# A third field's rows by one-hot matmuls in float32r, in a DeepFM forward pass

**Trace summary.** How to read it: one execution, slowest core, us unless ns; L and a number is a source line. 1 busy time by engine, 2 the same in 40 slices (tenths; PEclk the granted TensorE clock), 3 DMA queues, 4 the chain that set the end, 5 groups by cost and what they waited for, 6 DMA issues and landing times.

```text
span 506.1 us, 12543 instructions
## 1 busy us (share of the span) xinstructions
PE 404.1 (80%) x4935; PEld 361.5 (71%) x4935; DVE 372.9 (74%) x726; ACT 196.1 (39%) x419; POOL 373.3 (74%) x395
## 2 busy tenths in 40 slices
PE   0748828859798797979979796997979779797885
PEld 0247718649797795969969695885969669696775
DVE  3989929859596895959779595985959689595602
ACT  0747526423434234333333433243343423533433
POOL 5787777777777777777777777777777777777771
PEclk9976957959999898998979999898999979899898
DMA  8951311213112111111111112121211111111110
GB/s 234 340 132 25 101 14 13 26 14 23 18 15 25 13 24 13 21 16 14 24 14 24 13 18 19 14 24 14 24 13 16 22 13 13 14 14 16 13 16 5
DMA packets 21167, 18.03 MB, mean 36 GB/s; under 512 B 8380, under 2 KB 18988, under 8 KB 21020
## 3 DMA queue, kind: packets, MB, share of 16 engines
q0 software_dynamic: 12512, 6.63, 13.0%
q1 hardware_dynamic: 8492, 11.12, 8.5%
q10 hardware_dynamic: 144, 0.01, 0.0%
HBM read 17.73 MB, written 0.01 MB: 35 GB/s over the span
## 4 chain that ended last, share of the span: by engine, by line
POOL 72%; issue 24%; PE 1%; DMA 1%; POOLq 0%; DVE 0%; ACT 0%
POOL rows L321 72%; PE pw L659 1%; DMA rows<-in_table,fslot 0%; DMA findex<-in_field_index 0%; POOLq L79 0%; PE pt L732 0%; PE pf L732 0%; POOLq L330 0%; PE pt L738 0%; ACT h L880 0%; PE pt L652 0%; DVE scaled L512 0%; POOLq L333 0%; DVE fslot L357 0%; DVE fslot L353 0%
## 5 line engine op out<-in xcount | busy, mean ns | idle before, releaser
L321 POOL DMA_INDIRECT rows<-in_table,fslot x391 | 373.1, 954 | 122.2 <-issue 118.9
L639 PE MATMUL pf<-own_part,q_hot 128*128 128x264 bf16 x975 | 130.0, 296 | 0.0
L776 ACT ACTIVATE weight<-pw 128x784 f32<-128x784 f32 x128 | 98.6, 827 | 64.2 <-PE pw L609 63.8
L639 PEld LDWEIGHTS pf<-own_part,q_hot 128*128 128x128 bf16 x975 | 101.2, 105 | 21.1 <-issue 0.2
L688 PE MATMUL pt<-xt,w_sb 128*128 128x128 f32 x840 | 100.7, 282 | 1.9 <-ACT xt L820 1.9
L688 PEld LDWEIGHTS pt<-xt,w_sb 128*128 128x128 f32 x840 | 99.5, 199 | 3.2 <-ACT xt L820 2.8
L412 DVE TENSOR_TENSOR lo_hot<-lo,beside 120x2048 bf16<-120x2048 bf16 x64 | 77.6, 1213 | 0.0
L488 DVE TENSOR_TENSOR scaled<-rows,beside 128x832 f32<-128x832 f32 x15 | 15.3, 1022 | 83.5 <-DMA rows<-in_table,fslot 83.4
L609 PE MATMUL pw<-hi_part,lo_hot 120*128 120x98 bf16 x1024 | 59.7, 211 | 16.5 <-DVE hi_part L415 9.1
L679 PE MATMUL pt<-ident,scaled 128*128 128x128 f32 (+1 forms) x105 | 21.6, 367 | 62.6 <-DVE weighted L490 62.6
L609 PEld LDWEIGHTS pw<-hi_part,lo_hot 120*128 120x128 bf16 x1024 | 52.9, 100 | 23.8 <-issue 17.5
(11 more groups left out here) (97 smaller groups left out, 281.9 us busy)
## 6 DMA issues: line engine op xcount, KB each, us to landing
rows<-in_table,fslot POOLq DMA_INDIRECT x391, 2.4
piece<-in_own_table SPq DMA_DIRECT2D x4, 660.0 KB, 7.0
orow<-in_own_index SPq DMA_DIRECT2D x13, 128.0 KB
w_sb<-in_w SPq DMA_DIRECT2D x1, 1536.0 KB
weight<-in_video_t SPq DMA_DIRECT2D x1, 1024.0 KB, 8.1
piece<-in_own_table SPq DMA_DIRECT2D x2, 396.0 KB, 3.3
ttable<-in_title_table SPq DMA_DIRECT2D x1, 784.0 KB, 8.8
w_sb<-in_w SPq DMA_DIRECT2D x1, 512.0 KB
```

The source lines that it names most:

```text
L321: pool.indirect_dma_start(out=rows[s][:, f, :], out_offset=None, in_=table, in_offset=bass.IndirectOffsetOnAxis(ap=fslot[s][:, f:f + 1], a ...
L639: last = nc.tensor.matmul(pcand, q_hot[k][:, j, :], own_part[k][part][:, j, :], start=(j == 0 and part == 0), stop=(j == JS - 1 and part = ...
L776: nc.scalar.activation(weight[:, :, first_item:first_item + 2 * n].rearrange("p h (b i) -> p b h i", i=n), pw[:, 2 * half:2 * half + 2, 0: ...
```

**Starting point.**

- median of 3 runs: 507.21 us (506.64 to 507.53)
- profiled execution: 507.88 us, span 506.1 us
- busy: PE / DVE / ACT / POOL: 404.1 / 372.9 / 196.1 / 373.3 us
- granted TensorE clock, mean: 0.915

**Reference program.**

```python
# B = 2048, F = 26 fields, V = 12500 rows each, E = 32, L = 20 words, VT = 6250
idx = Xi[:, :, 0]
fm_first_order = first_tables[f_idx, idx] * Xv
emb = second_tables[f_idx, idx] * Xv[:, :, None]
sum_emb = sum(emb, axis=1)
fm_second_order = 0.5 * (sum_emb * sum_emb - sum(emb * emb, axis=1))
title_emb = sum(title_table[title_feature] * title_value[:, :, None], axis=1)
video_emb = video_feature @ video_W.T + video_b
deep_emb = concatenate([emb.reshape(B, F * E), title_emb, video_emb], axis=1)
x = relu(deep_emb @ W1 + b1)          # 896 -> 512
x = relu(x @ W2 + b2)                 # 512 -> 256
total = sum(fm_first_order, 1) + sum(fm_second_order, 1) + sum(x, 1) + bias[0]
```

**Modification.** A third field (23) is looked up by one-hot matmuls from tile 3 on. Each table stands in SBUF as two float32r parts; a group has 14 candidates (462 numbers), so that there are 7 blocks, and 14 matmuls a field. The groups are now rows that are 896 apart. The slots of all gathers are worked out at the start for tiles 1 to 15 together, and so are the groups' numbers, which go through DRAM; the loop only copies or loads them. The one-hots are float32r and have two buffers for three fields. The third field's matmuls follow the second layer. Some buffers are shared or loaded tile by tile, and the scratch of the dynamic DMAs is set to 4096.

```diff
-OWN = 2
+OWN = 3
...
-CAND = 8
-C_BITS = CAND.bit_length() - 1
-VP = -(-V // CAND) * CAND
+CAND = BANK // EA - 1
 JS = -(-V // (CAND * P))
+QS = JS * P
+C_MULT, C_BITS = 147, 10
 CW = CAND * EA
-PJ = 5
+PJ = 2
 PIECES = [(k, j, min(j + PJ, JS)) for k in range(OWN) for j in range(0, JS, PJ)]
 SLOTS = 2
-A_STAGES = [range(0, 7), range(7, JS)]
+FIRST_PIECES = 2
+PER_TILE = (len(PIECES) - FIRST_PIECES) // 2
+A_STAGES = [range(0, 3), range(3, JS)]
...
-        own_part = [[sb(f"own_part{k}_{part}", [P, JS, CW], bf16) for part in range(PARTS)] for k in range(OWN)]
-        orow = [sb(f"orow{s}", [P, OWN, P], i32) for s in range(2)]
-        oneg = sb("oneg", [P, OWN, P])
-        osum = sb("osum", [P, OWN, P])
-        oclamped = sb("oclamped", [P, OWN, P], i32)
-        oq = sb("oq", [P, OWN, P], i32)
-        q_row = sb("q_row", [P, OWN, P], f16)
-        q_of = sb("q_of", [P, JS, 2], f16)
-        q_hot = [sb(f"q_hot{k}", [P, JS, P], bf16) for k in range(OWN)]
+        own_high = [sb(f"own_high{k}", [P, JS, CW], f32r) for k in range(OWN)]
+        own_rest = [sb(f"own_rest{k}", [P, JS, CW], f32r) for k in range(OWN)]
+        q_row = [sb(f"q_row{s}", [P, OWN, P], f16) for s in range(2)]
+        q_of = sb("q_of", [P, JS])
+        q_hot = [sb(f"q_hot{i}", [P, JS, P], f32r) for i in range(2)]
+        own_c = sb("own_c", [P, TILES, OWN], i32)
...
+            reload_words(2, 0)
+            sp.wait_ge(q_step, 7)
+            sp.dma_start(q_rows[0, :, :], own_q[:]).then_inc(q_written, 16)
+            sp.wait_ge(q_written, 16)
+            load_q(FIRST, 1)
+            load_q(FIRST + 1, 0)
...
+            def first_slots():
+                fi, neg = findex[:, 0, :], fneg[:, 0, :]
+                nc.vector.tensor_scalar(neg, fi, 0, V, ALU.is_lt, ALU.mult).then_inc(index_step, 1)
+                dve.wait_ge(index_step, 1)
+                nc.vector.tensor_tensor(fslot[0][:], neg, fi, ALU.add).then_inc(index_step, 1)
+                dve.wait_ge(index_step, 2)
+                nc.vector.tensor_scalar(neg, fslot[0][:], 0, V - 1, ALU.max, ALU.min).then_inc(index_step, 1)
+                dve.wait_ge(index_step, 3)
+                nc.vector.tensor_tensor(fslot[0][:], neg, fbase[:], ALU.add).then_inc(index_ready, 1)
+            def other_slots():
+                fi, neg = findex[:, 1:TILES, :], fneg[:, 1:TILES, :]
+                own = own_c[:, 1:TILES, :]
+                base = fbase[:].unsqueeze(1).to_broadcast([P, TILES - 1, F])
+                nc.vector.tensor_scalar(neg, fi, 0, V, ALU.is_lt, ALU.mult).then_inc(slots_step, 1)
+                dve.wait_ge(slots_step, 1)
+                nc.vector.tensor_tensor(fi, neg, fi, ALU.add).then_inc(slots_step, 1)
+                dve.wait_ge(slots_step, 2)
+                nc.vector.tensor_scalar(neg, fi, 0, V - 1, ALU.max, ALU.min).then_inc(slots_step, 1)
+                dve.wait_ge(slots_step, 3)
+                nc.vector.tensor_tensor(fi, neg, base, ALU.add).then_inc(slots_ready, 1)
+                nc.vector.tensor_copy(own, neg[:, :, G:F]).then_inc(slots_step, 1)
+                dve.wait_ge(slots_step, 4)
+                nc.vector.tensor_scalar(own, own, LO_BITS, None, ALU.arith_shift_right).then_inc(slots_step, 1)
+                dve.wait_ge(slots_step, 5)
+                nc.vector.tensor_scalar(own, own, C_MULT, None, ALU.mult).then_inc(slots_step, 1)
+                dve.wait_ge(slots_step, 6)
+                nc.vector.tensor_scalar(own, own, C_BITS, None, ALU.arith_shift_right).then_inc(slots_ready, 1)
+                dve.wait_ge(slots_ready, 2)
             def prepare(t, s):
-                fi = findex[:, t, :]
-                if not isinstance(t, int) or t > 0:
-                    dve.wait_ge(index_ready, t)
-                nc.vector.tensor_scalar(fneg[:], fi, 0, V, ALU.is_lt, ALU.mult).then_inc(index_step, 1)
-                dve.wait_ge(index_step, 3 * t + 1)
-                nc.vector.tensor_tensor(fslot[s][:], fneg[:], fi, ALU.add).then_inc(index_step, 1)
-                dve.wait_ge(index_step, 3 * t + 2)
-                nc.vector.tensor_scalar(fneg[:], fslot[s][:], 0, V - 1, ALU.max, ALU.min).then_inc(index_step, 1)
-                dve.wait_ge(index_step, 3 * t + 3)
-                nc.vector.tensor_tensor(fslot[s][:], fneg[:], fbase[:], ALU.add).then_inc(index_ready, 1)
-                dve.wait_ge(index_ready, t + 1)
-                nc.vector.tensor_scalar(ocand[s][:], fslot[s][:, G:F], CAND - 1, None, ALU.bitwise_and)
-            def words(t):
-                index, value = tindex[:, t, :], tvalue[:, t, :]
+                nc.vector.tensor_copy(fslot[s][:], findex[:, t, :]).then_inc(index_ready, 1)
+                nc.vector.tensor_copy(ocand[s][:], own_c[:, t, :]).then_inc(cand_moved, 1)
...
-                    nc.vector.tensor_tensor(by_two(hi_hot[i]), pairs(key2, c, W), against(W),
+                    nc.vector.tensor_tensor(by_two(hi_part[c]), pairs(key2, c, W), against(W),
                                             ALU.is_equal).then_inc(hi_hot_ready, 1)
...
+            def subtract_high(n):
                 k, a, b = PIECES[n]
+                dve.wait_ge(high_ready, n + 1)
+                nc.vector.tensor_tensor(own_rest[k][:, a:b, :], piece[n % SLOTS][:, 0:b - a, :],
+                                        own_high[k][:, a:b, :], ALU.subtract).then_inc(rest_ready, 1)
...
+            def own_rows():
+                dve.wait_ge(own_row_loaded, 16)
+                nc.vector.tensor_scalar(own_neg, own_row, 0, V, ALU.is_lt, ALU.mult).then_inc(q_step, 1)
...
+                nc.vector.scalar_tensor_tensor(own_q[:], own_w, float(-QS), own_row, ALU.mult,
+                                               ALU.add).then_inc(q_step, 1)
+            def own_one_hots(t, s, k):
+                before, of = (k - 2) % OWN, t if k >= 2 else t - 1
+                if not isinstance(t, int) or of >= FIRST:
+                    dve.wait_ge(candidates_summed[before], of - FIRST + 1)
+                nc.vector.tensor_tensor(q_hot[(s + k) % 2][:], q_row[s][:, k, :].unsqueeze(1).to_broadcast([P, JS, P]),
+                                        q_of_p.unsqueeze(2).to_broadcast([P, JS, P]),
                                         ALU.is_equal).then_inc(q_hot_ready[k], 1)
...
                     fields(u, s, prepared=True)
                     one_hots(t + 1, [2])
                     look_up(t + 1, 1 - s, 0)
+                    own_one_hots(t + 1, 1 - s, 2)
                     one_hots(t + 1, [3])
-                    words(t + 2)
-                    own_rows(t + 2, s, u + s)
+                    words(t + 2, s, u + 2)
+                    look_up(t + 1, 1 - s, 1)
                     one_hots(t + 2, [0])
-                    own_one_hots(t + 2, 0)
-                    look_up(t + 1, 1 - s, 1)
+                    dve.wait_ge(q_loaded[s], 16 * (u + s))
+                    own_one_hots(t + 2, s, 0)
+                    look_up(t + 1, 1 - s, 2)
                     one_hots(t + 2, [1])
-                    own_one_hots(t + 2, 1)
+                    own_one_hots(t + 2, s, 1)
...
-            def candidates(t, k, js):
+            def candidates(t, s, k, js):
+                hot = q_hot[(s + k) % 2]
                 if js[0] == 0:
                     pe.wait_ge(q_hot_ready[k], t - FIRST + 1)
                     pe.wait_ge(picked_ready, OWN * (t - FIRST) + k + 1)
                 for j in js:
-                    for part in range(PARTS):
-                        last = nc.tensor.matmul(pcand, q_hot[k][:, j, :], own_part[k][part][:, j, :],
-                                                start=(j == 0 and part == 0), stop=(j == JS - 1 and part == PARTS - 1))
+                    nc.tensor.matmul(pcand, hot[:, j, :], own_high[k][:, j, :], start=(j == 0), stop=False)
+                    last = nc.tensor.matmul(pcand, hot[:, j, :], own_rest[k][:, j, :], start=False, stop=(j == JS - 1))
...
-                if own and not before_last:
-                    candidates(t + 1, 1, range(JS))
+                if own:
+                    candidates(t + 1, 1 - s, 1, range(JS))
...
+                if own and not before_last:
+                    candidates(t + 1, 1 - s, 2, range(JS))
...
-        "own_table": c(own.reshape(OWN, JS, P, CW).transpose(2, 0, 1, 3)),
-        "own_index": c(np.asarray(r_Xi)[:, G:, 0].T.reshape(1, OWN, B)),
+        "table": c(table.reshape(F * V, EA)),
+        "own_table": c(own.reshape(OWN, CAND, JS, P, EA).transpose(3, 0, 2, 1, 4).reshape(P, OWN, JS, CW)),
...
-    nc = bacc.Bacc("TRN2", target_bir_lowering=False, num_devices=1)
+    nc = bacc.Bacc("TRN2", target_bir_lowering=False, num_devices=1, dynamic_dma_scratch_size=4096)
```

More of the change, by code:

```diff
@@ L23 @@
 VIDEO = slice(FREST, FREST + E)
+VIDEO_OF = [slice(FREST, FREST + E), slice(FREST + E, FREST + 2 * E)]
 TITLE = slice(FREST + E, P)
@@ L32 @@
 VCHUNK = 512
+VTILES = VCHUNK // P
 BANK = 512
@@ L71, in build @@
           video_b, w1, b1, w2, b2, bias, field_base, word_constants, counting_row,
```

(211 more changed lines are left out.)

36 lines of the change are left out of this document (7 added, 29 removed).

**After the run.** The kernel now needs 3.2% less time.

The kernel after takes 490.67 us (median of 4 runs, 489.0 to 491.97) against 506.92 us before (median of 4): a ratio of 0.9677, 95% interval 0.965 to 0.9705. It is 16.2 us faster. The profiled execution took 490.87 us with a span of 489.1 us, 17.0 us less than before.

A forecast was written before the change was run, and what follows sets the result against it. GpSimd's stream of 391 gathers, 1.26 us each, was taken as the bound. Removing 13 gave 507.2 - 16.4 = 490.8 us, with a little for waits 491.5 us; range 489 to 499 us.

The forecast's parts named there:

- The sum: GpSimd's gather stream, tiles 3 to 15: 13 gathers of 1.26 us go, 507.2 - 16.4 = 490.8 us, with waits 491.5 us.
- a little for new waits: Between TensorE and VectorE, for the third field: waits may cost a little, taking 490.8 us to 491.5 us.
- a longer start: At the kernel's start, with twelve pieces of table: a lesser risk of lost time, no size given.
- The smaller scratch for dynamic DMAs: GpSimd's gathers: each might get slower from the smaller DMA scratch; a lesser risk, no size given.
- 42 float32r matmuls of 462 columns: TensorE's look-ups in a loop tile: 0.20 us each, 8.6 us a tile, against 9.1 us for the 78 before.
- At most 2.4 us a tile more: VectorE in a loop tile: one-hots and look-ups less slot arithmetic add at most 2.4 us, inside 4.3 us of idle time.
- The strongest rival: TensorE's look-ups: 0.41 us a float32r matmul, 17.4 us a tile, about 570 us in all; slower had chance 0.13.
- the allowance for waits: TensorE in a tile, under the strongest rival: its waits lift 32 us to about 35 us.

**Why the prediction was right.**

The main cause: the kernel is paced by GpSimd's stream of gathers at 1.26 us each, and the change takes 13 of 391 out of it; everything that it adds runs beside the stream. Two runs show it from both sides. With field 23 gathered again and all else of the change kept, the time went back to 507.57 us, 0.9989 of the kernel before (0.9969 to 1.0009). With the third look-up left out and the 378 gathers kept, it stayed at 490.59 us, where the changed kernel has 490.67 us (ratios to the kernel before of 0.9651 and 0.9677).

- *The sum.* The prediction took 13 gathers of 1.26 us, 16.4 us, off 507.2 us, which leaves 490.8 us, allowed a little for new waits and said 491.5 us. The medians differ by 16.2 us, and no cost of waits is seen. That the bare sum meets the median within 0.2 us is partly luck: in the profiled executions two terms that it left out nearly cancel. The gathers of the tiles 0 to 2 take 1.0 us longer (the first of tile 3 starts at 105.85 us in place of 104.81 us; the prediction named a longer start only as a risk), so that the last gather starts 15.5 us earlier, at 479.30 us in place of 494.84 us. And the end behind it is 1.5 us shorter, 9.8 us against 11.3 us: the last share of the last tile has three gathers and not four, TensorE waits 1.3 us for it and not 3.2 us, and does the share's 16 matmuls in 1.95 us and not in 3.07 us. With field 23 gathered again this end took about 11.3 us again.
- *A gather's place in the stream costs its issue.* An instruction holds GpSimd 0.95 us and the next starts 0.30 us later, though the rows land only 2.4 us after the issue: the stream doesn't wait for the data. The Trainium skill, page "Perfetto Trace Analysis", section "DMA Instruction — SWDGE (GPSIMD)", says that the end which the profiler gives for such a DMA is the end of writing its descriptors, not of moving the data; the trace agrees, with 0.95 us busy and 2.4 us to landing. So the number of gathers is what counts here; all of them move the same bytes, and no run shows what larger or smaller ones would cost. The smaller scratch for dynamic DMAs, named as a lesser risk, cost nothing that can be seen: from tile 3 on a gather starts every 1.25 us, before as after.
- *TensorE.* 42 float32r matmuls of 462 columns were put at 0.20 us each, 8.6 us a tile. At full clock the trace shows them 0.21 us apart, 8.8 us a tile, less than the 9.1 us of the 78 bf16 matmuls that they replace: one float32r column costs about what one bf16 column cost (0.117 us for 264). By the Trainium skill, "TensorE: Matmul & The Clock Gate", section "Back-to-back issue gap", whose formula is for an isolated matmul at full clock, 462 columns would take an estimated 462/2.4 + 2.5 = 195 ns; the formula doesn't speak of float32r, and the trace's 210 ns is near it. For a sustained stream the same section of the Trainium skill has some 131 ns at 512 columns, and the float32r matmuls of these traces are not that fast.
- *VectorE.* At most 2.4 us a tile more was expected. Its busy time in a loop tile rose from 23.33 us to 25.16 us (means of eleven tiles), by 1.8 us. The parts: three one-hots of 1.08 us, 3.2 us for 2.0 us; three look-ups of 0.69 + 1.00 us, 5.1 us for 2.2 us; less 2.6 us of arithmetic that left the loop, for which 0.35 us of copies came in. The wait for gathers fell by 3.2 us in the mean, from 5.6 us to 2.4 us, which is nearly all the 1.25 us of the missing gather and this work.
- *The strongest rival.* A float32r matmul of 0.41 us would, the prediction said, make TensorE the limit, at 35 us a tile and 570 us in all. With each look-up matmul done twice, 0.42 us for each pair, TensorE did become the limit, but at 33.7 us a tile and 553.6 us. The rival's 35 us were 32 us of work and 3 us for waits; the run shows 33.7 us of work and no waits, so it is the allowance for waits that was mis-sized. The real matmul takes half of the rival's price, and so the rival didn't come about.

How far this goes on: with four gathers fewer in a tile the time fell to 451.5 us and a tile to 25.6 us, with VectorE and TensorE both at 25.0 us. Of 4 x 1.25 = 5.0 us a tile the kernel could use 3.1. The stream is thus the limit for another two gathers a tile; a third would be used in part, and then VectorE and TensorE are the limit together.

**What to carry to other kernels.**

When one engine issues a steady stream and the chain of waits is nearly all that stream, price a change by the instructions that it takes out of the stream, and ask of the work that replaces them only whether it fits under the new period. Read that room from two places: the time for which the next engine waits for the stream, and the same engines' busy time at full clock; here the first gave 2.4 us a tile, the second 3.3 us (25.3 us of VectorE in a tile of 28.6 us in which TensorE's clock stayed up), and the room was 3.1 us. To prove such a cause, put the removed instructions back while keeping all that was added, and take out what was added while keeping the removal.

**What the runs showed of the hardware.**

- TensorE's slow stretches come after waits, but not after each wait. In one tile of the changed kernel it stands still for 3.72 us, until the scaling is done, and 1.5 us into the work that follows the look-up matmuls are 0.39 us apart in place of 0.21 us: the granted clock is 0.50 there, the lower of its two levels (1.2 and 2.4 GHz). The windows of that tile (PE busy us and count, granted clock, DMA share, GB/s):

```profile
252.00:253.30 1.30, 1.29 (x10) 1.00 0.10 13
253.40:256.40 3.00, 3.00 (x12) 0.50 0.17 16
256.80:262.50 5.70, 5.70 (x55) 1.00 0.24 27
262.50:280.00 17.50, 16.05 (x219) 1.00 0.15 18
```

- In the tile before that one TensorE waited 2.11 us and its clock stayed at 1.00; in the tile behind it a wait of 2.26 us went with slow work again. What decides between the two is not shown. The tile before and that tile, with the columns of all engines as above:

```profile
222.20:250.80 28.60, 24.91 (x289) 22.76 (x289) 25.29 (x41) 11.47 (x26) 21.59 (x24) 1.00 0.15 19
250.80:279.70 28.90, 26.54 (x289) 24.15 (x289) 25.05 (x41) 10.98 (x25) 21.89 (x24) 0.94 0.16 19
```

- So the busy time of an engine whose clock falls overstates its work: the same 289 matmuls take 26.5 us in one tile and 24.9 us in the other. Where TensorE's wait for the scaling is gone (four gathers fewer, or each look-up matmul twice), the tiles shown have a granted clock of 1.00.
- The mean clock is no measure of the time here: in the profiled executions it was 0.881 without the third look-up and 0.916 with it, at the same speed (490.2 and 490.9 us).
